# Products that nobody reads in TensorE's idle stretches, from the start to the sixth slot of the first pass

**Profile.** How to read it: one execution, slowest core, us unless ns; L and a number is a source line. 1 busy time by engine, 2 the same in 40 slices (tenths; PEclk the granted TensorE clock), 3 DMA queues, 4 the chain that set the end, 5 groups by cost and what they waited for, 6 DMA issues and landing times.

```text
span 904.4 us, 24664 instructions
## 1 busy us (share of the span) xinstructions
PE 868.8 (96%) x6634; PEld 837.8 (93%) x6634; DVE 744.3 (82%) x3878; ACT 713.3 (79%) x2637; POOL 530.9 (59%) x646
## 2 busy tenths in 40 slices
PE   5789999999999999999999999999999999999995
PEld 4678999999999999999999999999999999999984
DVE  5268888889888888988888898888888888889983
ACT  4578888888888888888888888888888888888851
POOL 6745567755556776555577655557765555775210
PEclk9899999999999999999999999999999999999996
DMA  7545454554445544544554554455554444544310
GB/s 275 135 112 145 105 138 136 138 138 128 131 119 137 139 135 134 133 128 120 136 141 131 141 131 128 121 135 140 137 135 133 128 123 132 140 110 106 95 51 29
DMA packets 71258, 116.50 MB, mean 129 GB/s; under 512 B 15360, under 2 KB 45520, under 8 KB 71120
## 3 DMA queue, kind: packets, MB, share of 16 engines
q1 hardware_dynamic: 70592, 114.75, 46.8%
q10 hardware_dynamic: 528, 0.17, 0.1%
HBM read 41.79 MB, written 10.81 MB: 58 GB/s over the span
## 4 chain that ended last, share of the span: by engine, by line
PE 92%; ACT 3%; DVE 2%; POOL 1%; issue 1%; DMA 1%; SPq 0%; POOLq 0%; DVEq 0%; ACTq 0%
PE yP L531 32%; PE sharedP L400 18%; PE stP L515 9%; PE scoresP L490 8%; PE sharedP L426 4%; PE sharedP L461 4%; PE sharedP L444 4%; PE sharedP L446 3%; PE sharedP L467 2%; PE sharedP L430 2%; PE sharedP L448 2%; PE stP L502 2%; PE sharedP L436 1%; PE sharedP L453 1%; ACT prob L673 1%
## 5 line engine op out<-in xcount | busy, mean ns | idle before, releaser
L531 PE MATMUL yP<-rhs,probT 116*128 116x138 f32 x2560 | 353.4, 280 | 0.0
L673 ACT ACTIVATE prob<-scoresP,nm 128x116 f32<-128x116 f32 x1280 | 351.0, 364 | 0.0
L531 PEld LDWEIGHTS yP<-rhs,probT 116*128 116x128 f32 x2560 | 323.6, 189 | 1.3
L859 DVE SCALAR_TENSOR_TENSOR yp<-yP,prob 128x116 f32<-128x116 f32 x1280 | 276.5, 270 | 13.0 <-PE yP L531 12.7
L826 DVE TENSOR_REDUCE nm<-scoresP 128x4 f32<-128x464 f32 x320 | 202.5, 633 | 48.4 <-PE scoresP L490 48.0
L689 ACT ACTIVATE probT<-stP 116x512 f32<-116x512 f32 x320 | 193.3, 604 | 16.2 <-PE stP L515 16.2
L490 PE MATMUL scoresP<-ks,qs 96*128 96x240 f32 x640 | 135.8, 294 | 6.9 <-ACT prob L673 6.9
L515 PE MATMUL stP<-qs,ks 100*116 100x256 f32 x640 | 138.2, 297 | 0.8 <-ACT probT L689 0.7
L1100 POOL TENSOR_TENSOR clo<-cT,cvhi 128x464 fp32r<-128x464 f32 x32 | 37.7, 1177 | 133.3 <-DVE fsh L941 133.1
L490 PEld LDWEIGHTS scoresP<-ks,qs 96*128 96x128 f32 x640 | 101.7, 191 | 9.3 <-ACT prob L673 5.6
L859 DVE DVE_READ_ACCUMULATOR yp<-yP,prob 128x1 f32 x1280 | 103.1, 81 | 0.0
(11 more groups left out here) (141 smaller groups left out, 1820.5 us busy)
## 6 DMA issues: line engine op xcount, KB each, us to landing
xT<-in_xt SPq DMA_DIRECT2D x32, 384.0 KB, 3.4
qs<-qhi SPq DMA_DIRECT2D x128, 96.0 KB, 2.1
ks<-kdhi SPq DMA_DIRECT2D x128, 90.0 KB, 2.1
xn_both<-in_x SPq DMA_DIRECT2D x32, 320.0 KB, 3.1
out_y<-y_both SPq DMA_DIRECT2D x32, 320.0 KB, 2.6
qs<-qhi SPq DMA_DIRECT2D x128, 64.0 KB, 2.0
cT<-in_ctxt SPq DMA_DIRECT2D x32, 240.0 KB, 3.8
ks<-kdhi SPq DMA_DIRECT2D x128, 60.0 KB, 2.0
```

Source lines behind the costliest of these rows:

```text
L531: last = mm(yP[u % 2][:, q, h * YW:(h + 1) * YW], probT[:, u % 2, h, q * P:(q + 1) * P], rhs[b % 2][:, PAIR_AT[u], h * ZW:h * ZW + YW], st ...
L673: last = nc.scalar.activation(prob[:, u, k, :], sc[:, k, 0:T], ACT.Exp, bias=nm[:, u // HALF, k // 2, k % 2, u % HALF:u % HALF + 1])
L859: last = v.scalar_tensor_tensor(yp[:, 2 * q + h, :], yP[u % 2][:, q, at:at + T], 1.0, prob[:, u, 2 * q + h, :], ALU.mult, ALU.mult, accum_ ...
```

**Old kernel.**

| | before |
|---|---|
| median of 3 runs | 904.94 us |
| lowest, highest | 904.16, 906.55 us |
| the profiled execution: own time, span | 906.17, 904.4 us |
| mean granted TensorE clock | 0.985 |
| PE busy | 868.8 us (96%) |
| VectorE, ScalarE, GpSimd busy | 744.3, 713.3, 530.9 us |
| chain of work that ended last, share of TensorE | 92% |

**Reference program.**

```python
q = heads(hidden_states @ W_q)                      # (32, 20, 256, 16)
k_t, v_t = heads(text_ehs @ W_k), heads(text_ehs @ W_v)
probs_t = softmax(einsum('bhsd,bhtd->bhst', q, k_t) * attn_scale)
text_out = einsum('bhst,bhtd->bhsd', probs_t, v_t)
k_ip, v_ip = heads(ip_ehs @ W_k_ip), heads(ip_ehs @ W_v_ip)
qsem = l2norm(einsum('bhst,bte->bhse', probs_t, text_ehs))
sem = einsum('bhse,bne->bhsn', qsem, l2norm(ip_ehs))
fused = einsum('bhsd,bhnd->bhsn', q, k_ip) * attn_scale + 0.5 * sem
ip_out = einsum('bhsn,bhnd->bhsd', softmax(fused) * mask, v_ip)
out = (text_out + ip_out) @ W_out + b_out + hidden_states
```

**Modification.** A helper `keep_busy(n)` issues n products into a part of the bank `yP[0]` that no other instruction reads: `ones` by `ones` with 128 columns (float32) in the first form, a piece of `Wqhi` with 384 columns (fp32r) in the second. Seven go ahead of the norms, nine ahead of the first key projection, five ahead of each of the two projections of queries of sequence 1, and five behind the scores in each of slots 0 to 5 of the first pass.

```diff
+            def keep_busy(n, warm=True):
+
+                if warm:
+                    for _ in range(n):
+                        mm(yP[0][:, 1, 0:CP], Wqhi[:, 0, 0:P], Wqhi[:, 0, :], start=True, stop=True)
+                else:
+                    for _ in range(n):
+                        mm(yP[0][:, 1, 0:P], ones[:], ones[:], start=True, stop=True)
...
+            pe.wait_ge(ones_set, 1)
+            keep_busy(7, warm=False)
             ip_norms()
+            keep_busy(9, warm=False)
             bank_piece(K_ROWS, 0)
             ip_spread()
             bank_piece(K_TRANSPOSED, 0)
             ip_keys()
-            for first in FIRST_PIECES[2:]:
-                bank_piece(*first)
+            for piece, b in FIRST_PIECES[2:]:
+                if b == 1:
+                    keep_busy(5)
+                bank_piece(piece, b)
             scores(0, 0)
             scores(0, 1)
...
                     scores(*unit(b, s + 2))
+                    if b == 0 and s < UNITS - 4:
+                        keep_busy(5)
                     if s % HALF == HALF - 1:
                         max_transposes(b, s // HALF)
```

**Effect.** New time over old: 0.9966, so close to no change.

The median went from 906.26 us (904.16 to 907.36, 6 runs) to 902.60 us (901.66 to 903.30, 6 runs). The ratio is 0.9966 with a 95% interval of 0.9956 to 0.9977, which is 3.1 us less (2.1 to 4.0 us). The two medians by themselves lie 3.7 us apart; what follows goes by the ratio and its interval.

What follows compares the result with a forecast made beforehand. In the first 56 us the chain of waits was taken to alternate between slow-clocked TensorE and the copies emptying its one shared bank. Savings of 5.4 us less 1.7 added give 3.7 us, so 901.2 us, range 898.4 to 905.0.

Steps and rivals of the forecast that it cites:

- The first key projection saves 1.8 us: At the start: the first key projection at 2.4 GHz takes 1.30 us less and its low part 0.49 us less.
- The second key projection and the query projection save 1.7 and 1.4 us: At 33.61 and 40.58 us: full clock saves 1.17 plus 0.49 us if the low part was slow, and 1.4 us.
- The stretch behind 51 us saves 0.5 us: At 52 us, granted clock 0.50: about 0.5 us saved per microsecond like that, of which one was counted.
- Two sets on the path cost 1.7 us: Sets ahead of the keys' second transposition and the query projection at 40.58 cost 0.8 and 0.9 us; most others fall into waits.
- The start is kept to the end: Whole kernel: with TensorE busy for 96% of the span, a start 3.7 us earlier should be kept to the end.

**Why the prediction was right in its sum, and where its terms missed.**

The forecast was a gain of 3.7 us, from 904.9 to 901.2 us, because products that fill TensorE's idle time keep its clock at 2.4 GHz. Measured were 3.1 us (ratio 0.9966, 0.9956 to 0.9977), to 902.6 us. The main cause of the gain is the granted clock. Before, TensorE ran at 0.50 for three stretches of about 3.4 us between 33.8 and 54.3 us, behind idle times of 1.1 to 2.3 us; after, every window there is at 1.00. With the same instructions in the same places, but with 2 columns instead of 384 and 1 instead of 128, the clock fell to 0.50 again and the kernel took 905.7 us against 905.4 before. So it is the work of the array, not the order of the instructions, that makes the gain.

The Trainium skill says in "TensorE: Matmul & The Clock Gate", Part 1 (The HAM clock gate), that the array runs at 1.2 GHz unless activity releases it to 2.4, and that products follow each other at N / 1.2 GHz when cold and N / 2.4 GHz plus 2.5 ns when warm, from which an estimate for 320 columns is 267 and 136 ns. The traces agree with the cold figure and lie somewhat above the warm one: the key projection's products of 320 columns follow each other every 0.27 us when slow and every 0.15 us at 1.00.

Term by term:

- *The first key projection saves 1.8 us.* This step failed in size: the stretch from it to the first query projection went from 7.95 to 7.08 us, 0.9 us, and a kernel without the products at the start took 7.33 us in one execution, so their part may be less. The forecast took the clock as kept from the added products on. They ended at 7.9 us, the projection began at 10.3, and the clock fell at about 11.8 us, until 15.2. With eighteen products in place of nine the idle time ahead of the projection shrank from 2.3 to 1.5 us, the clock held and the stretch took 5.79 us, which is 2.2 us less than before. That kernel was no faster (902.8 us): in its profile TensorE then waited 1.4 us for GpSimd's spreading of the keys, the clock fell there, and the stretch up to the second key projection took 2.25 us longer than with nine, 1.7 of them at the low clock. Two other variants waited about as long there (1.3 and 1.4 us) and kept the clock, so this loss isn't shown to be due to the eighteen products.
- *The second key projection and the query projection save 1.7 and 1.4 us.* With both at full clock and no added products between, as the kernel with the start products alone happened to have them, the stretch from the one to the image values took 9.96 us against 12.56: 2.6 us instead of 3.1, from one execution each.
- *The stretch behind 51 us saves 0.5 us.* Too small: from the image values to the first value products it went from 9.56 to 7.85 us, 1.7 us. The forecast counted one microsecond at half clock; the value projection, the scores ahead of it and the transposed scores were all in it.
- *Two sets on the path cost 1.7 us.* The sum came out, but not from two sets: the stretch from the second key projection to the image values takes 11.65 us with the sets and 9.96 without, 1.7 us at the same clock, and four sets, not two, stand on the chain of waits. Leaving out the two that the forecast meant, behind the scores of slots 0 and 2, took 1.1 us off this stretch. The kernel was no faster by its interval (902.4 us): in its profile TensorE then waited 1.7 us for exponentials instead of 1.1, the clock fell, and the value projection ran at half speed. A variant with all these sets waited 2.0 us there and kept its clock, so it isn't shown that the two sets were needed.
- *The start is kept to the end.* Nearly: the terms add up to 3.5 us at the first value products (0.9 + 2.6 + 1.7 - 1.7), and 3.1 us are left at the end.

So the mechanism held, and the sum came close by luck: two terms that were too large by 0.9 and 0.5 us stood against one that was too small by 1.2, as far as one pair of profiles tells.

The change also looked better than it is in one pair of profiles: their spans differ by 4.2 us, of which 1.06 us is the first key weights landing at 7.41 instead of 8.46 us. Over all the kernels profiled here that landing came between about 7 and 8.9 us, with and without the products at the start (8.90 and 7.83 us in two of them), so nothing shows it as an effect of theirs.

What stays open: how much of the 3.1 us is due to the start and how much to the later sets. Each alone gave about half (ratios 0.9984 and 0.9985), with intervals of more than a us to either side.

**What to carry to other kernels.**

Where a tuned kernel fills up at the start, compare a block's duration early and late, and the granted clock beside it: what a short idle time costs in clock can be had back with products that nobody reads, as far as they fill waits that are there anyway. Count what they cost on the path (here 1.7 us of about 5.2 gained), and look for the engine that ends last next before lengthening them. Compare profiles from an event inside the kernel, not from zero, when the first load lands at a different time in each.

**What the runs showed of the hardware that was not expected.**

- The clock fell after quite short idle times: 1.7 us (38.3 to 40.0 us, 0.50 from 40.6) in the kernel before. It did not fall after every one: with the sets of five products alone, without the products at the start, TensorE idled for 2.0 us ahead of the scores of slot 8, and the clock stayed at 1.00. So the length of the idle time alone doesn't tell whether it falls.
- The record of the clock begins at 1.00, while products at 11.3 us in the kernel before follow each other every 0.27 us, the rate of 0.50. At the start the durations tell the clock, not the column. Two of these products, and two of the same projection for a later sequence at 1.00 (timeline; start, us):

```profile
12.00 0.47 PE L426 MATMUL sharedP<-Wkhi,cvhi 128*116 128x320 f32 x1
12.27 0.47 PE L426 MATMUL sharedP<-Wklo,cvhi 128*116 128x320 f32 x1
...
60.80 0.31 PE L426 MATMUL sharedP<-Wkhi,cvhi 128*116 128x320 f32 x1
60.94 0.31 PE L426 MATMUL sharedP<-Wklo,cvhi 128*116 128x320 f32 x1
```

- VectorE's split of the output weights, which sets the scores of slot 8, took between 2.7 and 4.0 us in the kernels profiled, and what differs is mostly which of its instructions ran beside a GpSimd subtraction. In the kernel before it took 3.2 us, and the subtraction ran beside its first instruction; with the sets of five alone it took 4.0 us, and the subtraction ran beside a cast of one row. This cast in the kernel before, and with the sets of five alone together with GpSimd's subtraction there (timelines; start, us):

```profile
48.22 0.32 DVE L814 CAST Wolo<-xn_both 1x320 fp32r<-1x320 f32 x1
```

```profile
45.63 1.42 POOL L1144 TENSOR_TENSOR qlo<-qlo,qhi 128x512 fp32r<-128x512 f32 x1
45.92 1.31 DVE L828 CAST Wolo<-xn_both 1x320 fp32r<-1x320 f32 x1
```

The cast ends at 47.23 us, right behind the subtraction at 47.05. The Trainium skill says in "SBUF — State Buffer", "Who interferes with whom", that VectorE in a two-port mode and GpSimd contend for one pair of ports, and that the one that issues first holds it for its whole instruction while the other blocks. The trace fits that for this cast, whose mode no run shows; no run here took the subtraction away to show it.
